# One slot less between a head's scores and its turned scores, and another place for the input loads in SyncE's order

## The chip, the core and the metric

One core of one Trainium2 chip runs the whole layer in one launch. The metric is the device time in microseconds (us) of that core. The kernel before took 1196.0 us, the median of three runs that lie between 1195.64 and 1196.52 us.

## The reference

The reference is a decoder layer for 16 batches of 256 tokens with 256 channels. It has three parts, each with a residual and a layer norm:

```python
x = _layernorm(x + _L0_attn_ref(x, A, B, W, b))          # state-space mixing
x = _layernorm(x + _L0_xattn_ref(x, ctx_1024, ctx_1024, ...))
x = _layernorm(x + _L0_ffn_ref(x, ...))                  # 16 experts, 64 tokens each

# the first part: u = x B^T, h_t = A h_(t-1) + u_t, output h W^T + b
# the second part, 16 heads of 16 channels, keys within 50 positions:
q = q * cos + _rotate_half(q) * sin
k = k * cos + _rotate_half(k) * sin
scores = jnp.einsum('bhqd,bhkd->bhqk', q, k) / np.sqrt(D_K)
scores = jnp.where(dist <= WINDOW, scores, -1e9)
p = jax.nn.softmax(scores, axis=-1)
out = jnp.einsum('bhqk,bhkd->bhqd', p, v)
```

The change touches only the first two parts. The third part (a router, a choice of 64 tokens for each expert, and the expert products) stays as it is.

## The kernel before

**Phases.** `program` runs `mixing` (the first two parts, for all 16 batches), then `routing`, then `experts`. `mixing` fills about the first 520 us. It is written by hand for five engines, each with its own list of work; they meet only through semaphores. There is no scheduler: each engine does its own list strictly in the order in which the code writes it.

**Steps and slots.** Every engine runs the same sequence of steps `i` from -2 (SyncE from -1) to 17. In step `i` the 16 heads of batch `i` go through 16 slots `t` = 0 to 15, and the projections of neighbouring batches are placed in fixed slots between them. The table `DELAY` tells which batch a projection works on: U and Y (the state-space part) are two batches ahead of the heads, so step `i` computes U of batch `i + 2`; X, K, Q and V are one ahead; O, OX and R (the output projection and what follows) are two behind.

**One head.** In slot `t` TensorE makes the scores of head `t` (`heads`, L460). VectorE adds the mask and keeps each row's negated maximum (`maxima`, L740, tile `nmax`). After four heads TensorE turns the maxima (`turn_maxima`, L472, in slots 1, 5, 9, 13), ScalarE keeps them in `nmaxT` (L633), and SyncE copies them with two DMAs into row 96 of `q_stack` (L281). `LAG` slots after the scores TensorE computes the turned scores with that row as a seventh part (`turned_heads`, L486 and L488, tile `scoreT`), and ScalarE takes the exponential (L622). Every fourth slot TensorE multiplies four heads' probabilities with the values (`gather`, L505). VectorE copies out the sums (L788), ScalarE and GpSimd invert them (L640, L642, L386 to L391), and VectorE multiplies (L793, tile `attnT`).

**SyncE's list.** SyncE issues nearly all DMAs of this phase, in one list. For each batch: 24 copies of 64 KB that put the high and low parts of k and q into the operand stacks (`stack`, L298), 8 small copies of maxima (`maxima`, L281), one store of 256 KB (`x_rows<-x2cur`, L336), and three loads of 256 KB (`load_x`: `xin` L246 and `xT` L247; `load_c`: `cT` L250). Before the first k copy of low parts it waits for GpSimd's `low_k` (L373).

**What reads the loads.** `xT` of batch `i + 2` is the operand of U in slot 5 of step `i` on TensorE. `xin` of the same batch is read by GpSimd as `xb` (L405), near the start of step `i`. Both wait for one semaphore, `x_in`, which counts both DMAs. `xin` and `xT` have two buffers each, used by batches in turn. GpSimd's list in a step is: `inverse` (three instructions, group -4), `xb`, `rope_k`, `raw_k`, `rope_q`, `inverse` (group -3), `raw_q`, `low_k`, `low_q`, then the other two `inverse` groups and the deviations of the two layer norms.

Of the kernel before, what the change touches and what calls it, by code (L numbers as in the profile page):

```python
# [38 lines left out]
WINDOW = 50  # L39
SPAN = P + WINDOW  # L40
FIRST = P - WINDOW
LAG = 10
HID = 128
NE = 16
CAP = 64
# [58 lines left out]
def mixing(nc, dram, keep):  # L104
# [5 lines left out]
    with ExitStack() as ctx:  # L110
# [72 lines left out]
        xb_ready = sem("xb_ready")  # L183
# [30 lines left out]
        def uses(it, name, before=0):  # L214

            return it.lin(1, 1 - DELAY[name] - before)
# [18 lines left out]
        def group(t, lag):  # L235

            return (t - lag) // HG
# [5 lines left out]
        @block.sync  # L243
        def _(sp):
            def load_x(par, b):
                sp.dma_start(xin[par][:], dram["x"][b].rearrange("(t p) d -> p t d", p=P)).then_inc(x_in[par], 16)  # L246
                sp.dma_start(xT[par][:], dram["xT"][b].rearrange("(k p) s -> p k s", p=P)).then_inc(x_in[par], 16)  # L247

            def load_c(par, b):
                sp.dma_start(cT[par][:], dram["cT"][b].rearrange("(k p) s -> p k s", p=P)).then_inc(c_in[par], 16)  # L250

            sp.dma_start(wb[:], weight("mix_BT")).then_inc(const_in["wb"], 16)
            load_x(0, 0)
            sp.dma_start(ww[:], weight("mix_WT")).then_inc(const_in["ww"], 16)
            load_c(0, 0)
            sp.dma_start(wk[:], weight("WkT")).then_inc(const_in["wk"], 16)
            sp.dma_start(cos[:], dram["cos"]).then_inc(const_in["rope"], 16)
            sp.dma_start(sin[:], dram["sin"]).then_inc(const_in["rope"], 16)
            sp.dma_start(wq[:], weight("WqT")).then_inc(const_in["wq"], 16)
            load_x(1, 1)  # L260
            sp.dma_start(wv[:], weight("WvT")).then_inc(const_in["wv"], 16)
            sp.wait_ge(wo_zeroed, 1)
            for q in range(HG):
                sp.dma_start(wo[32 * q:32 * q + DH, :, :], wo_rows[q]).then_inc(const_in["wo"], 16)
            sp.dma_start(wo[DH:DH + 1, 0, :], dram["bo"].partition_broadcast(1)).then_inc(const_in["wo"], 16)
            sp.dma_start(rw1[:], weight("rw1")).then_inc(const_in["rw1"], 16)
            sp.wait_ge(fixed_set, FIXED)

            def met():

                sp.sem_inc(sp_met, 1)

            def maxima(it, g):

                if has(it, g):
                    sp.wait_ge(nmax_kept, it.lin(NG, g + 1))
                    met()
                    par = (it.r + (g < 0)) % 2
                    f = 2 * (g % NG)
                    for a in range(2):  # L280
                        sp.dma_start(q_stack[par][TOP:TOP + 1, a, f:f + 2, :].bitcast(F32),  # L281
                                     nmaxT[g % 2][HG * a:HG * a + HG, :].bitcast(F32)).then_inc(nmax_in[g % 2], 16)

            def stack(it, half, which, kind):

                part, landed = (high, high_ready) if kind == "high" else (low, low_ready)
                par = (it.r + 1) % 2
                sp.wait_ge(landed[which], it.lin(1, 2))
                met()
                f = slice(4 * half, 4 * half + 4)  # L290
                for c in range(3):
                    if PARTS[which][c] == kind:
                        for a in range(2):
                            rows = slice(STACK * a + DH * c, STACK * a + DH * c + DH)
                            dst = q_stack[par][rows, a, f] if which else k_stack[par][rows, f]
                            p = 64 * a + 32 * half
                            src = part[which][p:p + 32].rearrange("p f s -> p (f s)")
                            sp.dma_start(dst.rearrange("d (k f) s -> d k (f s)", f=KT).bitcast(F32),  # L298
                                         src.bitcast(F32)).then_inc(stacked[half][which], 16)

            def step(it):
                maxima(it, -1)
                if it.batch(3):
                    sp.wait_ge(ready["U"], uses(it, "U", 1))
                    met()
                    sp.wait_ge(xb_ready, it.lin(1, 2))
                    met()
                    load_x((it.r + 1) % 2, it.lin(1, 3))
                if it.batch(2):
                    if it.at_least(0):  # L310
                        sp.wait_ge(ready["V"], uses(it, "V", 1))
                        met()
                    load_c(it.r % 2, it.lin(1, 2))
                maxima(it, 0)
                if there(it, "K"):
                    if it.at_least(1):
                        sp.wait_ge(scoreT_ready, it.lin(NH, -NH // 2))
                    stack(it, 0, 0, "high")
                    stack(it, 0, 0, "low")
                    stack(it, 0, 1, "high")  # L320
                maxima(it, 1)
                if there(it, "Q"):
                    stack(it, 0, 1, "low")
                    if it.at_least(1):
                        sp.wait_ge(scoreT_ready, it.lin(NH, 0))
                    stack(it, 1, 0, "high")
                maxima(it, 2)
                if there(it, "Q"):
                    stack(it, 1, 0, "low")
                    stack(it, 1, 1, "high")  # L330
                    stack(it, 1, 1, "low")
                if there(it, "O"):
                    sp.wait_ge(x2_ready, it.lin(1, -1))
                    sp.wait_ge(ready["OX"], uses(it, "OX"))
                    met()
                    sp.dma_start(dram["x2"][bass.ds(it.lin(S, -2 * S), S), :].rearrange("(t p) d -> p t d", p=P),  # L336
                                 x2cur[:]).then_inc(x2_kept, 16)

            for i in (-1, 0, 1):
                step(Iter(0, i, 4))  # L340
            with sp.Fori(0, 2) as j:
                for r in (2, 3, 4, 5):
                    step(Iter(j, r, 4))
            for i in range(10, 18):
                step(Iter(0, i, 4))
            sp.wait_ge(x2_kept, 16 * NB + 1)

# [89 lines left out]
        def _(pe):  # L437
# [53 lines left out]

            def gather(it, t):

                g = group(t, 15)
                if has(it, g):
                    vpar = (it.r + (g < 0)) % 2
                    pe.wait_ge(probs_ready, it.lin(NH, HG * (g + 1)))
                    pe.wait_ge(freed["V"], it.lin(1, 1 if g >= 0 else 0))
                    if has(it, g + 2):
                        pe.wait_ge(nmax_kept, it.lin(NG, g + 3))  # L500
                    else:
                        pe.wait_ge(attnT_ready, it.lin(NG, g - 1))
                    for k in range(TT):
                        for q in range(HG):
                            mm = nc.tensor.matmul(attn[g % 2][32 * q:32 * q + 32, k * FIRST:k * FIRST + SPAN],  # L505
                                                  vp[vpar][:, k, HG * (g % NG) + q, :],
                                                  probsT[g % 2][:, 2 * (q // 2) + k, q % 2, :],
                                                  start=(k == 0), stop=(k == TT - 1), skip_group_check=True)
                    mm.then_inc(attn_ready, 1)
# [19 lines left out]
            def step(it):  # L529
                fill = it.fixed and it.i == -1  # L530
                for t in range(NH):
# [1 line left out]
                    if t in (1, 5, 9, 13):  # L533
                        turn_maxima(it, t)
                    turned_heads(it, t)
                    if t in (3, 7, 11, 15):
                        gather(it, t)
                    if t == (0 if fill else 1) and there(it, "K"):
                        first_use(it, "K", "wk")
# [58 lines left out]
        def _(act):  # L598
# [35 lines left out]

            def invert_sums(it, t):

                g = group(t, 17)
                if has(it, g):
                    act.wait_ge(sums_ready, it.lin(NG, g + 1))
                    nc.scalar.activation(sums_log[:], sums[g % 2][:], ACT.Ln).then_inc(sums_log_ready, 1)  # L640
# [33 lines left out]
            def step(it):  # L674
                fill = it.fixed and it.i == -1
                for t in range(NH):
# [4 lines left out]
                        biased(it, 0)  # L681
                    if t == 1 and there(it, "X"):
                        columns(it, "X", x1T)
                    if t in (1, 5, 9, 13):
                        invert_sums(it, t)
                    if t == 4 and there(it, "Q"):
                        biased(it, 1)
# [23 lines left out]
        def _(dve):  # L711
# [68 lines left out]
            def step(it):  # L780
                for t in range(NH):
                    maxima(it, t)
                    if t % 4 == 0 and has(it, group(t, 16)):

                        g = group(t, 16)
                        dve.wait_ge(attn_ready, it.lin(NG, g + 1))
                        met()
                        nc.vector.stream_shuffle(sums[g % 2][:], attn[g % 2][:, 0:S], sums_from).then_inc(sums_ready, 1)  # L788
                    if t % 4 == 3 and it.batch(-1):

                        g = group(t, 19)
                        dve.wait_ge(inverse_ready, it.lin(NG, g + 1))
                        nc.vector.tensor_tensor(attnT[(it.r + 1) % 2][:, g % NG, :], attn[g % 2][:, 0:S], inverse[g % 2][:],  # L793
                                                ALU.mult).then_inc(attnT_ready, 1)
# [597 lines left out]
```

## Time and profile before

| | |
|---|---|
| median of three runs | 1196.0 us (1195.64 to 1196.52) |
| the profiled execution: its time | 1196.0 us |
| its span, first to last instruction | 1194.2 us |
| TensorE busy in the span | 1044.8 us (87%) |
| VectorE / ScalarE / GpSimd busy | 665.1 / 542.5 / 675.8 us |
| mean granted TensorE clock | 0.951 of full speed |

The profile is of one execution. PE is TensorE, DVE VectorE, ACT ScalarE, POOL GpSimd, and SPq the queue from which SyncE issues DMAs; L and a number is a line of the kernel. In a timeline each row is a stretch of equal instructions: start and duration in us, engine, line, operation, output<-inputs, how many (xN), and in brackets how long the engine stood idle before it and what ended that.

### The profile page before, as it was taken

How to read it: one execution, taken by the hardware profiler on the slowest of the kernel's cores; microseconds unless marked ns; L12 is line 12 of the kernel's file. 1: busy time of each engine (PE TensorE's matmuls, PEld its weight loads, DVE VectorE, ACT ScalarE, POOL GpSimd, SP SyncE). 2: the span in 40 equal slices, each digit the busy share in tenths (PEclk: the TensorE clock that was granted, in tenths of full speed). 3: DMA queues.
4: the chain of work that ended last, by engine and by line, in shares of the span. 5: the costliest groups of instructions: out<-in, count | busy, mean ns of one | idle time of the engine just before them, and what ended most of it. 6: DMA issues, size and time to landing. Idle time of an engine off the chain costs nothing.

```text
span 1194.2 us, 22663 instructions
## 1 busy us (share of the span) xinstructions
PE 1044.8 (87%) x6564; PEld 879.4 (74%) x6564; DVE 665.1 (56%) x2184; ACT 542.5 (45%) x1179; POOL 675.8 (57%) x808
## 2 busy tenths in 40 slices
PE   5799998999899998761599999999999999999990
PEld 3677776777677776540488888888888888888880
DVE  4677776777677776408344544444543444443427
ACT  1255554555455555430345545445544445444431
POOL 6366665666566665310446565565665665665453
PEclk9899999999999999965699999999999999999995
DMA  5333333333323322031434544454544554544348
GB/s 162 102 93 91 100 90 93 81 97 92 92 76 101 93 73 64 10 125 34 158 93 111 115 75 93 114 110 106 118 68 96 117 105 110 118 57 106 49 77 258
DMA packets 91203, 117.19 MB, mean 98 GB/s; under 512 B 14049, under 2 KB 66402, under 8 KB 90978
## 3 DMA queue, kind: packets, MB, share of 16 engines
q1 hardware_dynamic: 65394, 81.97, 23.1%
q0 software_dynamic: 24576, 33.57, 17.0%
q8 instruction: 42, 0.69, 0.3%
q10 hardware_dynamic: 1136, 0.51, 0.2%
q14 instruction: 55, 0.45, 0.1%
HBM read 65.41 MB, written 29.36 MB: 79 GB/s over the span
## 4 chain that ended last, share of the span: by engine, by line
PE 41%; DVE 4%; issue 3%; ACT 2%; DMA 1%; POOL 0%; ACTq 0%; DVEq 0%; SPq 0%; POOLq 0%
PE y_bank L1133 15%; PE gate_bank L1133 12%; PE value_bank L1133 12%; PE turn_bank L1143 2%; DVE w_lo L1269 2%; ACT w_hi L1201 1%; DVE hidden L1288 1%; DMA acc_rows<-y,slots_now 1%; DVE last L1312 1%; DVE stats L1319 1%; DMA raw<-in_w 1%; POOL acc_rows L1096 0%; DVE xT_lo L1274 0%; DVE mv L1323 0%; ACT y L1226 0%
## 5 line engine op out<-in xcount | busy, mean ns | idle before, releaser
L1096 POOL DMA_INDIRECT acc_rows<-y,slots_now x128 | 209.4, 1636 | 186.7 <-ACT y L1226 163.0
L1288 DVE TENSOR_TENSOR hidden<-gate,value_bank 128x512 f32<-128x512 f32 x128 | 88.0, 687 | 253.7 <-ACT gate L1235 244.7
L740 DVE CUSTOM_DVE_ANT_0 scored<-score,band 128x178 f32<-128x178 f32 x512 | 150.8, 338 | 96.5 <-PE score L460 90.8
L1235 ACT ACTIVATE gate<-gate_bank 128x512 f32<-128x512 f32 x128 | 76.6, 598 | 221.9 <-PE value_bank L1133 215.9
L1077 POOL DMA_INDIRECT rows<-x_rows,rows_now x128 | 137.2, 1072 | 60.0 <-issue 46.2
L622 ACT ACTIVATE probsT<-scoreT 128x356 f32<-128x356 f32 x256 | 119.0, 467 | 107.1 <-PE scoreT L488 103.8
L460 PE MATMUL score<-k_stack,q_stack 96*128 96x178 f32 x512 | 121.6, 321 | 32.0 <-DVE nmax L740 20.4
L1133 PE MATMUL y_bank<-w_hi,h_hi 128*128 128x256 f32 x512 | 146.6, 286 | 0.0
L1133 PE MATMUL y_bank<-w_hi,h_lo 128*128 128x256 f32 x512 | 144.4, 282 | 0.0
L1133 PE MATMUL y_bank<-w_lo,h_hi 128*128 128x256 f32 x512 | 144.0, 281 | 0.0
L386 POOL TENSOR_TENSOR inverse<-sums,rough 128x256 f32<-128x256 f32 x64 | 51.4, 803 | 140.2 <-ACT rough L642 139.7
L460 PEld LDWEIGHTS score<-k_stack,q_stack 96*128 96x128 f32 x512 | 90.9, 194 | 52.0 <-DVE nmax L740 30.9
L488 PE MATMUL scoreT<-q_stack,k_stack 97*128 97x356 f32 x256 | 115.8, 454 | 0.0
L1133 PE MATMUL gate_bank<-xT_hi,w_hi 128*128 128x512 f32 x256 | 102.7, 401 | 9.3 <-DVE xT_lo L1274 6.1
L1133 PE MATMUL value_bank<-xT_hi,w_hi 128*128 128x512 f32 x256 | 102.1, 399 | 0.0
L1133 PE MATMUL gate_bank<-xT_lo,w_hi 128*128 128x512 f32 x256 | 101.8, 397 | 0.0
L1133 PE MATMUL value_bank<-xT_lo,w_hi 128*128 128x512 f32 x256 | 101.7, 397 | 0.0
L1133 PE MATMUL value_bank<-xT_hi,w_lo 128*128 128x512 f32 x256 | 101.7, 397 | 0.0
L1133 PE MATMUL gate_bank<-xT_hi,w_lo 128*128 128x512 f32 x256 | 101.6, 397 | 0.0
L1226 ACT ACTIVATE y<-y_bank,weight_of 128x256 f32<-128x256 f32 x128 | 61.2, 478 | 80.5 <-PE y_bank L1133 74.7
L1133 PEld LDWEIGHTS y_bank<-w_lo,h_hi 128*128 128x128 f32 x512 | 96.5, 188 | 0.0
L1133 PEld LDWEIGHTS y_bank<-w_hi,h_hi 128*128 128x128 f32 x512 | 96.4, 188 | 0.1
(149 smaller groups left out, 2328.8 us busy)
## 6 DMA issues: line engine op xcount, KB each, us to landing
raw<-in_w SPq DMA_DIRECT2D x48, 512.0 KB
k_stack<-high_k SPq DMA_DIRECT2D x128, 64.0 KB, 2.2
q_stack<-high_q SPq DMA_DIRECT2D x128, 64.0 KB, 2.3
xin<-in_x SPq DMA_DIRECT2D x16, 256.0 KB, 2.8
xT<-in_xT SPq DMA_DIRECT2D x16, 256.0 KB, 3.1
cT<-in_cT SPq DMA_DIRECT2D x16, 256.0 KB, 3.6
k_stack<-low_k SPq DMA_DIRECT2D x64, 64.0 KB, 2.3
q_stack<-low_q SPq DMA_DIRECT2D x64, 64.0 KB, 2.3
```

Source lines behind the costliest of these rows:

```text
L386: nc.gpsimd.tensor_tensor(inverse[b][:], sums[b][:], rough[b][:], ALU.mult).then_inc(inverse_chain, 1)
L460: mm = nc.tensor.matmul(score[t % 2][:, q * SPAN:(q + 1) * SPAN], q_stack[par][0:TOP, t % 2, t // 2, q * P:(q + 1) * P], k_stack[par][0:TO ...
L488: nc.tensor.matmul(out, k_stack[par][0:TOP + 1, f, k * P:(k + 1) * P], q_stack[par][0:TOP + 1, :, f, k * FIRST:k * FIRST + SPAN], start=Fa ...
L622: nc.scalar.activation(probsT[g % 2][:, u % HG, :, :].rearrange("p a s -> p (a s)"), scoreT[u % 2][:, 0:2 * SPAN], ACT.Exp, scale=1.0 / DH ...
L740: op = nc.vector.tensor_tensor_reduce(scored[t % 2][:, q, :], score[t % 2][:, q * SPAN:(q + 1) * SPAN], band[:, q, :], -1.0, BIG, ALU.add, ...
L1077: nc.gpsimd.indirect_dma_start(rows[:, c, :], None, dram["x2"], bass.IndirectOffsetOnAxis(ap=rows_now[par][:, c:c + 1], axis=0)).then_inc( ...
L1096: nc.gpsimd.indirect_dma_start(dram["acc"][c], bass.IndirectOffsetOnAxis(ap=slots_now[it.r % 2][:, c:c + 1], axis=0), y[m][:], None, compu ...
L1133: mm = nc.tensor.matmul(out, a[x], b[z], start=(n == 1), stop=(n == 3 * len(pairs)))
L1143: mm = nc.tensor.transpose(turn_bank[k][:, m * P:(m + 1) * P], rows[:, CB * h + m, k * P:(k + 1) * P], ident[:])
L1226: nc.scalar.activation(y[m][:], y_bank[m % 2][:, 0:D], ACT.Copy, scale=weight_of[:, bass.ds(it.i, 1), CB * h + m]).then_inc(y_scaled, 1)
L1235: nc.scalar.activation(gate[f % 2][:], gate_bank[f % 2][:], ACT.Silu).then_inc(gate_ready, 1)
L1288: nc.vector.tensor_tensor(hidden[f % 2][:], gate[f % 2][:], value_bank[f % 2][:], ALU.mult).then_inc(hidden_ready, 1)
```

## The change

`LAG` becomes 9, so each turned head comes one slot earlier after its scores, and the work that hangs on it moves one slot earlier too: `gather` (slots 2, 6, 10, 14), the inversion of the sums on ScalarE (slots 0, 4, 8, 12), the copy of the sums (slots 3, 7, 11, 15) and the multiplication (slots 2, 6, 10, 14) on VectorE. `turn_maxima` and all projections keep their slots.

On SyncE, `load_x` is issued for batch `i + 2` in step `i` (it was batch `i + 3`), together with `load_c` at the head of the step's list, ahead of the copy of maxima of group -1. Its condition is now that V of batch `i` and `xb` of batch `i` are done. The copy of k's low parts into the second half of the stack moves from behind `maxima(it, 2)` to in front of it. SyncE's loop takes three rounds of four steps instead of two.

```diff
-LAG = 10
+LAG = 9
             def step(it):
-                maxima(it, -1)
-                if it.batch(3):
-                    sp.wait_ge(ready["U"], uses(it, "U", 1))
-                    met()
-                    sp.wait_ge(xb_ready, it.lin(1, 2))
-                    met()
-                    load_x((it.r + 1) % 2, it.lin(1, 3))
                 if it.batch(2):
                     if it.at_least(0):
                         sp.wait_ge(ready["V"], uses(it, "V", 1))
                         met()
+                        sp.wait_ge(xb_ready, it.lin(1, 1))
+                        met()
+                        load_x(it.r % 2, it.lin(1, 2))
                     load_c(it.r % 2, it.lin(1, 2))
+                maxima(it, -1)
                 maxima(it, 0)
...
                     stack(it, 1, 0, "high")
+                    stack(it, 1, 0, "low")
                 maxima(it, 2)
                 if there(it, "Q"):
-                    stack(it, 1, 0, "low")
                     stack(it, 1, 1, "high")
                     stack(it, 1, 1, "low")
...
-            with sp.Fori(0, 2) as j:
+            with sp.Fori(0, 3) as j:
...
-                g = group(t, 15)
+                g = group(t, 14)
...
-                    if t in (3, 7, 11, 15):
+                    if t in (2, 6, 10, 14):
                         gather(it, t)
...
-                g = group(t, 17)
+                g = group(t, 16)
...
-                    if t in (1, 5, 9, 13):
+                    if t in (0, 4, 8, 12):
                         invert_sums(it, t)
...
-                    if t % 4 == 0 and has(it, group(t, 16)):
+                    if t % 4 == 3 and has(it, group(t, 15)):
...
-                    if t % 4 == 3 and it.batch(-1):
+                    if t % 4 == 2 and it.batch(-1):
...
-                        g = group(t, 19)
+                        g = group(t, 18)
```

On SyncE, from the second half of one step to the loads at the head of the next, the kernel before has these rows (`x_rows<-x2cur` is the store that ends a step; ISA and REGISTER_ALU rows only compute addresses):

```order
76 L298 DMA k_stack<-high_k 16x2x512 x4
77 L276 REGISTER_ALU
78 L281 DMA q_stack<-nmaxT 1x4x128 x2
79 L298 DMA k_stack<-low_k 16x2x512 x2
80 L298 DMA q_stack<-high_q 16x2x512 x4
81 L298 DMA q_stack<-low_q 16x2x512 x2
82 L333 REGISTER_ALU
83 L336 ISA
84 L336 DMA x_rows<-x2cur 128x2x256
85 L276 REGISTER_ALU
86 L281 DMA q_stack<-nmaxT 1x4x128 x2
87 L246 ISA
```

There `xin` and `xT` follow after row 87 and are those of batch `i + 3`. In the changed kernel the same place reads:

```order
71 L298 DMA k_stack<-high_k 16x2x512 x4
72 L298 DMA k_stack<-low_k 16x2x512 x2
73 L276 REGISTER_ALU
74 L281 DMA q_stack<-nmaxT 1x4x128 x2
75 L298 DMA q_stack<-high_q 16x2x512 x4
76 L298 DMA q_stack<-low_q 16x2x512 x2
77 L330 REGISTER_ALU
78 L333 ISA
79 L333 DMA x_rows<-x2cur 128x2x256
80 L246 ISA
81 L246 DMA xin<-in_x 128x2x256
82 L247 DMA xT<-in_xT 128x2x256
```

The two low copies stand ahead of the maxima, the loads stand right behind the store, and they are those of batch `i + 2`. The maxima of group -1 come behind `cT`, at row 85.

On TensorE, slots 9 to 11 of a step in the loop read before (`score` is `heads`, `attn<-ident,nmax` is `turn_maxima`, `attn<-probsT,vp` is `gather`, `work<-wv,cT` is V):

```order
271 L472 MATMUL attn<-ident,nmax 32x128
272 L486 MATMUL scoreT<-band_bf,ident_bf 128x356
273 L488 MATMUL scoreT<-q_stack,k_stack 128x356
274 L455 REGISTER_ALU
275 L460 MATMUL score<-k_stack,q_stack 128x178 x2
276 L483 REGISTER_ALU
277 L486 MATMUL scoreT<-band_bf,ident_bf 128x356
278 L488 MATMUL scoreT<-q_stack,k_stack 128x356
279 L455 REGISTER_ALU
280 L460 MATMUL score<-k_stack,q_stack 128x178 x2
```

After the change:

```order
275 L485 MATMUL scoreT<-q_stack,k_stack 128x356
276 L452 REGISTER_ALU
277 L457 MATMUL score<-k_stack,q_stack 128x178 x2
278 L483 MATMUL scoreT<-band_bf,ident_bf 128x356
279 L485 MATMUL scoreT<-q_stack,k_stack 128x356
280 L497 REGISTER_ALU
281 L502 MATMUL attn<-probsT,vp 32x178 x8
282 L452 REGISTER_ALU
283 L457 MATMUL score<-k_stack,q_stack 128x178 x2
```

The eight products of `gather` moved from behind the scores of slot 11 to in front of them. GpSimd's list keeps its order.

## Rows read from the trace of the kernel before

**Rows 1.** Windows: one whole step; length, busy time of each engine.
```profile
261.65:290.32 28.67, 27.29 (x202) 22.51 (x201) 21.51 (x101) 15.67 (x41) 19.11 (x29) 1.00 0.35 94
```
**Rows 2.** Timeline of PE in that step, two waits and a turned head.
```profile
281.30 0.46 PE L460 MATMUL score<-k_stack,q_stack 96*128 96x178 f32 x2 [0.52 <-DVE nmax L740]
...
288.08 0.46 PE L460 MATMUL score<-k_stack,q_stack 96*128 96x178 f32 x2 [0.74 <-DVE nmax L740]
...
291.81 0.45 PE L488 MATMUL scoreT<-q_stack,k_stack 97*128 97x356 f32 x1
```
**Rows 3.** Timeline of SyncE's DMA queue (SPq), one period.
```profile
278.25 1.20 SPq L298 DMA_DIRECT2D k_stack<-low_k  x2
279.57 2.47 SPq L298 DMA_DIRECT2D q_stack<-high_q  x4
...
285.14 3.25 SPq L298 DMA_DIRECT2D k_stack<-high_k  x4
288.59 1.29 SPq L281 DMA_DIRECT2D q_stack<-nmaxT  x2
...
293.96 1.19 SPq L298 DMA_DIRECT2D q_stack<-low_q  x2
295.45 0.41 SPq L336 DMA_DIRECT2D x_rows<-x2cur  x1
296.06 1.34 SPq L281 DMA_DIRECT2D q_stack<-nmaxT  x2
297.76 0.39 SPq L246 DMA_DIRECT2D xin<-in_x  x1
298.26 0.41 SPq L247 DMA_DIRECT2D xT<-in_xT  x1
298.85 0.37 SPq L250 DMA_DIRECT2D cT<-in_cT  x1
300.74 1.24 SPq L281 DMA_DIRECT2D q_stack<-nmaxT  x2
302.44 2.54 SPq L298 DMA_DIRECT2D k_stack<-high_k  x4
306.94 1.19 SPq L298 DMA_DIRECT2D k_stack<-low_k  x2
```
**Rows 4.** Timeline of POOL over the same stretch.
```profile
296.19 1.27 POOL L405 TENSOR_TENSOR xb<-xin,b_mix 128x512 f32<-128x512 f32 x1
297.42 1.77 POOL L361 TENSOR_TENSOR rope_k<-raw_k,cos 128x512 f32<-128x512 f32 x1
...
300.49 1.29 POOL L361 TENSOR_TENSOR rope_q<-raw_q,cos 128x512 f32<-128x512 f32 x1
301.93 1.02 POOL L386 TENSOR_TENSOR inverse<-sums,rough 128x256 f32<-128x256 f32 x1 [0.15 <-ACT rough L642]
303.15 0.40 POOL L389 TENSOR_SCALAR inverse<-inverse 128x256 f32<-128x256 f32 x1 [0.20 <-POOL inverse L386]
303.64 0.73 POOL L391 TENSOR_TENSOR inverse<-inverse,rough 128x256 f32<-128x256 f32 x1
...
305.56 1.27 POOL L373 TENSOR_TENSOR low_k<-raw_k,high_k 128x512 fp32r<-128x512 f32 x1
```
**Rows 5.** The page's DMA issues: KB each, median us from issue to landing.
```profile
xin<-in_x SPq DMA_DIRECT2D x16, 256.0 KB, 2.8
xT<-in_xT SPq DMA_DIRECT2D x16, 256.0 KB, 3.1
```
**Rows 6.** SPq timeline in step 0.
```profile
42.74 0.50 SPq L247 DMA_DIRECT2D xT<-in_xT  x1
```
**Rows 7.** SPq timelines, steps 2 and 13: low copies, and the maxima behind the store.
```profile
100.90 1.20 SPq L298 DMA_DIRECT2D k_stack<-low_k  x2
...
119.67 1.32 SPq L281 DMA_DIRECT2D q_stack<-nmaxT  x2
...
427.19 1.22 SPq L298 DMA_DIRECT2D k_stack<-low_k  x2
...
444.19 1.32 SPq L281 DMA_DIRECT2D q_stack<-nmaxT  x2
```
**Rows 8.** Timelines of SPq and PE where maxima come late.
```profile
68.35 1.30 SPq L281 DMA_DIRECT2D q_stack<-nmaxT  x2
...
71.13 0.31 PE L486 MATMUL scoreT<-band_bf,ident_bf 128*128 128x356 bf16 x1 [0.54 <-DMA q_stack<-nmaxT]
```

More of the change, by code:

```diff
@@ L340, in _ @@
                 step(Iter(0, i, 4))
-            with sp.Fori(0, 2) as j:
+            with sp.Fori(0, 3) as j:
                 for r in (2, 3, 4, 5):
                     step(Iter(j, r, 4))
-            for i in range(10, 18):
+            for i in (14, 15, 16, 17):
                 step(Iter(0, i, 4))
@@ L782, in step @@
                     maxima(it, t)
-                    if t % 4 == 0 and has(it, group(t, 16)):
-                        g = group(t, 16)
+                    if t % 4 == 3 and has(it, group(t, 15)):
+                        g = group(t, 15)
                         dve.wait_ge(attn_ready, it.lin(NG, g + 1))
```

## The prediction

> **What bounds the kernel now.** I read the windows view of whole steps first. A step of the mixing phase takes 28.67 us, of which TensorE is busy 27.29; VectorE, ScalarE and GpSimd are far below [rows 1]. So TensorE sets the pace, with 1.38 us of idling in each step. The PE timeline tells where: 0.52 us before the scores of slot 11 and 0.74 us before those of slot 15, both for VectorE, which is late there from the two layer norms [rows 2]. That is what an earlier turned head could win.
>
> Then I read the timeline of SyncE's queue, because the change puts other things in its order. It is nearly a second bottleneck. From the copy of `low_k` at 278.25 to the store at 295.45 it issues 25 DMAs almost without a gap, about 0.65 us each for the copies; after the loads it waits for the maxima of slot 5, for `high_k`, and for `low_k` at 306.94, 28.69 us after 278.25 [rows 3]. It works far behind TensorE: the store "at the end of step 8" and the loads "at the head of step 9" are issued at 295.45 and 297.76, while step 9 began on TensorE at 290.32, the end of [rows 1]. Today that harms nobody, as the x loaded there is used a whole step later.
>
> Last the timeline of GpSimd: `xb` starts at 296.19 and `low_k` ends 306.83, 10.64 us of work almost without a gap: `xb`, `rope_k`, `raw_k`, `rope_q`, three `inverse`, `raw_q`, `low_k` [rows 4]. And SyncE picks up `low_k` 0.11 us later [rows 3].
>
> **The change, part by part.**
>
> *The load of x.* In step `i` SyncE now loads the x of batch `i + 2`, which GpSimd's `xb` wants in the same step `i`, before `rope_k`, and TensorE's U in slot 5. In the kernel before, `xb` of step 9 starts at 296.19, but the load would start only where the copy of maxima behind the store starts today, 296.06 [rows 3, 4]. So GpSimd must wait, and `rope_k` to `low_k` are queued behind `xb`. SyncE in turn waits for `low_k` before it can issue the 25 DMAs that stand ahead of the next loads. That is a closed circle of one step's length which did not exist before:
>
> - from the start of the `low_k` copy to the row behind the store: 17.8 us in the step shown, 18.8 in step 2 and 17.0 in step 13 [rows 3, 7]. Fourteen such stretches lie between 16.2 and 19.6, with a mean of 18.0; I take 18.0. The order of two groups in it changes, their number does not;
> - the gap before `xin` is 0.36 us where that before the maxima is 0.20 [rows 3]: plus 0.2;
> - `xT` is issued 0.5 us after `xin` [rows 3] and lands 3.1 us after its issue [rows 5]: 3.6;
> - two hand-overs of 0.1 us, from the landing to GpSimd and from GpSimd to SyncE: 0.2;
> - GpSimd from `xb` to the end of `low_k`: 10.64 [rows 4]. When it is late, VectorE has done its rotations before and stands at the multiplication behind `inverse`, so `rope_k` should take the 1.29 us of its twin `rope_q` and not 1.77: I take 10.1.
>
> The sum is 18.0 + 0.2 + 3.6 + 0.2 + 10.1 = 32.1 us for a step, against 28.7. TensorE needs 27.3, so it does not set the pace any more; it will stand about 4.8 us in each step. I checked that nothing else in the circle ends later. From `xb`'s start (zero) `inverse` is through at about 7.3, VectorE's multiplication and scan at 9, Y on TensorE at 10.5; the maxima of group 1 are kept at about 11, when SyncE wants them at 14; the layer norm of O is done near 17, and the store, which needs it, comes at 27. SyncE never waits inside the 18.0.
>
> The Trainium skill bears on the middle term. "DMA: Bandwidth & Descriptors", section "Rules for kernel authors", says to issue a DMA early and wait for it late, so that its fixed cost lies under compute; the change does the opposite for x. Its section "Anatomy of one DMA" has about 2.0 us fixed plus bytes over 436 GB/s, 2.6 us for 256 KB. By that the circle would be an estimated 31.6 us and the total 6.5 us less; the trace's 3.1 us holds two loads in a row, and I use it. On GpSimd's term, "SBUF — State Buffer", section "SBUF: two separate sides", says that a VectorE operation with two SBUF inputs holds a port pair that GpSimd shares. The 1.77 us beside a VectorE rotation and 1.29 without agree with it.
>
> How many rounds of the circle? The x of batch 2 is issued where that of batch 3 is now, `xT` at 42.74 [rows 6], landed at 45.9. GpSimd has no `inverse` in step 0, so `low_k` comes 10.1 - 2.2 = 7.9 us later, and its copy at 53.9. From there to the copy of step 13, the last step that loads an x, are 13 rounds: 53.9 + 13 x 32.1 = 471.2. In the kernel before that copy starts at 427.19 [rows 7]. The shift is 44.0 us. The two stalls of TensorE and the slower clock behind them, at the turns of its loop, are in the 427.19; TensorE now has idle time to take them in, and they are not added again.
>
> *LAG 9 and what moves with it.* The work of all engines is the same. On VectorE, copying out the sums leaves slot 8, where the first layer norm makes it late; on GpSimd `inverse` comes earlier. This would remove most of TensorE's 1.38 us. But TensorE is no longer what is waited for, so in steps 0 to 13 it is worth nothing; if the circle were gone, it would be worth up to 18 us. After step 13 it may save about a slot in the emptying of the pipeline: -1.
>
> *The maxima.* The copy of group 2 now waits behind two `low_k` copies, 1.4 us, and is wanted by the turned head at 291.8 in place of one slot later [rows 2, 3]. It would start at 290.0, end at 291.3, and a copy is usable 1.5 us after its issue ended (69.65 to 71.13) [rows 8]: 292.8, one us late. The copy of group -1 goes behind three loads, 1.5 us later. Both fall into TensorE's 4.8 us of idling in the circle: nothing added. Without that cover they cost about 1 us in a step.
>
> *SyncE's third loop round.* One more jump; the gap at a jump is small beside the spread of the 18.0. Nothing.
>
> The sum on the profiled execution, whose own time of 1196.0 us equals the median: 1196.0 + 44.0 - 1 = 1239. Routing and experts are unchanged.
>
> **The rivals.**
>
> - *The loads are in time after all, and LAG 9 does its work.* If x landed before GpSimd wants it, the 1.38 us of idling would go in 13 steps: 1196 - 18 = 1178, faster. For it speaks that the waits of slots 11 and 15 are real. It decides if SyncE reaches the load 3.6 us before 296.2, which needs SyncE to be some 4 us less behind than [rows 3] show. Nothing in the change takes DMAs off SyncE's list.
> - *Only the maxima bind.* If x came in time, but the copy of group 2 came late: from the `low_k` copy to that turned head 292.8 - 278.25 = 14.5, and from the turned head at 291.8 to the next `low_k` copy at 306.94 15.1, less up to 0.7 for the earlier `inverse` on GpSimd: 28.9 to 29.6 in place of 28.7, in 13 steps 3 to 12 us: 1199 at its lower end. Against it stands the same row as above.
> - *The circle is heavier.* The loads now stand right behind the store of 256 KB; if they queue behind its bytes, x lands up to 1 us later. With 18.8 and 10.6 for the other terms a round is 34.4 and the time 1269. I expect one of these, not all three.
>
> **How the numbers follow.** The circle of about 32 us: 0.86, its time 1239. The heavier circle, above 1255: 0.05. Only the maxima: 0.03. In time and faster: 0.06. The circle's own bounds are 17.3 + 0.2 + 3.6 + 0.2 + 9.7 = 31.0 and 18.4 + 0.2 + 4.0 + 0.2 + 10.5 = 33.3 us; times 13 this is 14 us down and 16 us up. I give 1224 to 1255. A difference of 0.2%, 2.4 us, is about what a measurement can tell here from no change. Faster has 0.06, within 0.2% has 0.02, slower 0.92.
>
> **What would show it.** In the profile after: steps of about 32 us in the windows view; GpSimd idle before `xb`, ended by the DMA of `xT` or `xin`, 5 to 8 us in each step; TensorE with about 4.8 us of idling in a step, for the most part before Y in slot 8 and the scores behind it; SyncE with the same dense stretch of 18 us, the loads right behind the store, and the end of the phase some 43 us later. It would be wrong if GpSimd did not wait at `xb`, if a step stayed below 30 us, or if the dense stretch of SyncE grew shorter once TensorE paces it no more. The first would refute the circle, the other two its size.

## The result: 3.7% slower, and where the profile after shows it

The changed kernel takes 1240.8 us, the median of four runs (1233.1 to 1242.8), against 1195.8 us for the kernel before in the same comparison. The ratio is 1.0366, with a 95% interval from 1.0321 to 1.0411. 1239 was forecast. The profiled execution took 1240.8 us, its span is 1239.0 against 1194.2.

The windows view of step 8, which was 28.67 us long [rows 1], now reads (length; busy time of PE, PEld, DVE, ACT, POOL; granted clock; DMA share, GB/s), and below it step 12 for the clock:

```profile
291.02:323.17 32.15, 27.91 (x203) 22.36 (x202) 22.22 (x102) 15.63 (x41) 18.41 (x29) 1.00 0.32 84
...
420.98:454.36 33.38, 28.51 (x202) 23.67 (x201) 20.79 (x100) 15.31 (x41) 18.59 (x29) 0.95 0.31 82
```

The first row is 3.5 us longer than [rows 1], and TensorE idles 4.2 us in it, in place of 1.4. The timeline of SyncE's queue from the copy of `low_k` on is the counterpart of [rows 3]:

```profile
312.33 1.20 SPq L298 DMA_DIRECT2D k_stack<-low_k  x2
...
321.78 1.77 SPq L298 DMA_DIRECT2D k_stack<-low_k  x2
323.73 1.31 SPq L281 DMA_DIRECT2D q_stack<-nmaxT  x2
325.18 2.61 SPq L298 DMA_DIRECT2D q_stack<-high_q  x4
327.91 1.19 SPq L298 DMA_DIRECT2D q_stack<-low_q  x2
329.39 0.41 SPq L333 DMA_DIRECT2D x_rows<-x2cur  x1
330.15 0.41 SPq L246 DMA_DIRECT2D xin<-in_x  x1
330.65 0.45 SPq L247 DMA_DIRECT2D xT<-in_xT  x1
```

From the copy of `low_k` at 312.33 to the store at 329.39 SyncE issues 25 DMAs with hardly a pause, and x is issued 17.8 us after 312.33. GpSimd's timeline, the counterpart of [rows 4], shows the other half of the circle, before and behind that stretch:

```profile
302.28 1.27 POOL L402 TENSOR_TENSOR xb<-xin,b_mix 128x512 f32<-128x512 f32 x1 [6.93 <-DMA xT<-in_xT]
303.51 1.27 POOL L358 TENSOR_TENSOR rope_k<-raw_k,cos 128x512 f32<-128x512 f32 x1
304.86 1.61 POOL L365 TENSOR_TENSOR raw_k<-rope_k,rot_k 128x512 f32<-128x512 f32 x1
...
307.66 0.72 POOL L383 TENSOR_TENSOR inverse<-sums,rough 128x256 f32<-128x256 f32 x1
...
310.97 1.26 POOL L370 TENSOR_TENSOR low_k<-raw_k,high_k 128x512 fp32r<-128x512 f32 x1
...
333.71 1.26 POOL L402 TENSOR_TENSOR xb<-xin,b_mix 128x512 f32<-128x512 f32 x1 [6.42 <-DMA xT<-in_xT]
```

GpSimd stands 6.9 us before `xb`, for the load of x. From `xb` to the end of `low_k` it takes 9.95 us (302.28 to 312.23), and 0.1 us later SyncE goes on. Once around, from `xb` to `xb`, is 31.4 us here. `rope_k` takes 1.27 us where it took 1.77 [rows 4].

The waits view of the phase (0 to 580 us; engine, tile and line, what it waited for: total us, times, longest) has a row that the kernel before did not have, the first of these:

```profile
POOL xb L402 <- DMA xT<-in_xT: 92.3, 14, 11.9
PE scoreT L483 <- DMA q_stack<-nmaxT: 32.5, 27, 2.8
PE work L515 <- DVE state L802: 23.5, 15, 3.2
PEld work L515 <- DVE state L802: 25.5, 14, 3.5
```

Fourteen waits, one for each x that is loaded inside a step. TensorE's idling is turned heads waiting for their copied maxima, and Y waiting for the state of VectorE, itself behind GpSimd's `inverse`. The matmuls' waits for VectorE's `nmax` [rows 2] are all but gone (0.4 us between 84 and 480 us). The page's DMA rows, the counterpart of [rows 5], are each 0.2 us slower:

```profile
xin<-in_x SPq DMA_DIRECT2D x16, 256.0 KB, 3.0
xT<-in_xT SPq DMA_DIRECT2D x16, 256.0 KB, 3.3
```

### The profile page after: what moved, and what is told of

The parts are those of the page before. It is cut to its first block and busy times, and to the rows that moved or that the text cites. A ratio compares the mean times of both kernels' runs of the same rounds, so it can differ in the third digit from the quotient of the medians.

```text
span 1239.0 us, 22698 instructions
## 1 busy us (share of the span) xinstructions
PE 1058.1 (85%) x6564; PEld 886.8 (72%) x6564; DVE 668.3 (54%) x2184; ACT 542.9 (44%) x1179; POOL 667.4 (54%) x808
## 5 line engine op out<-in xcount | busy, mean ns | idle before, releaser
L457 PE MATMUL score<-k_stack,q_stack 96*128 96x178 f32 x512 | 127.0, 332 | 14.9 <-issue 7.9
L485 PE MATMUL scoreT<-q_stack,k_stack 97*128 97x356 f32 x256 | 118.7, 465 | 0.0
L483 PE MATMUL scoreT<-band_bf,ident_bf 128*128 128x356 bf16 x256 | 85.6, 334 | 32.8 <-DMA q_stack<-nmaxT 32.5
L383 POOL TENSOR_TENSOR inverse<-sums,rough 128x256 f32<-128x256 f32 x64 | 47.1, 735 | 93.5 <-ACT rough L639 93.5
```

Of the source, the lines that this page charges most:

```text
L383: nc.gpsimd.tensor_tensor(inverse[b][:], sums[b][:], rough[b][:], ALU.mult).then_inc(inverse_chain, 1)
L457: mm = nc.tensor.matmul(score[t % 2][:, q * SPAN:(q + 1) * SPAN], q_stack[par][0:TOP, t % 2, t // 2, q * P:(q + 1) * P], k_stack[par][0:TO ...
L483: nc.tensor.matmul(out, ident_bf[:], band_bf[:, k, :].unsqueeze(1).to_broadcast([P, 2, SPAN]), start=True, stop=False)
L485: nc.tensor.matmul(out, k_stack[par][0:TOP + 1, f, k * P:(k + 1) * P], q_stack[par][0:TOP + 1, :, f, k * FIRST:k * FIRST + SPAN], start=Fa ...
```

## The experiments

Two theories stood against each other. **The circle:** x is loaded in the step that needs it, `rope_k` to `low_k` are queued behind `xb` on GpSimd, and the next load is queued behind `low_k`'s copy and 24 further DMAs on SyncE. **The maxima:** with LAG 9 and later copies, turned heads wait for them, and this costs the time. All ratios below are against the kernel before, on the same chip. Where x is loaded one step ahead again, SyncE's loop has two rounds again too.

**The load alone, on the kernel before.** LAG stays 10; only SyncE's loads change.

```diff
 # kernel before, SyncE's step and loop
-                maxima(it, -1)
-                if it.batch(3): ... load_x((it.r + 1) % 2, it.lin(1, 3))
                 if it.batch(2):
+                        ... load_x(it.r % 2, it.lin(1, 2))
                     load_c(it.r % 2, it.lin(1, 2))
+                maxima(it, -1)
-            with sp.Fori(0, 2) as j:
+            with sp.Fori(0, 3) as j:
```

> The kernel before with LAG 10, where only the loads of x move: batch i + 2 in step i, at the head of SyncE's list, with the three rounds of SyncE's loop. Theory (the circle): a step takes 32 us as in the changed kernel, GpSimd waits before xb in some 14 steps, 1236 to 1244 us. Rival (LAG 9 or the later copies of maxima are needed for the loss): near the kernel before, 1194 to 1202 us.

Measured: 1231.3 us (1229.6 to 1239.2), ratio 1.0298 (1.0257 to 1.0340). The move of the loads brings some 36 of the 44 us without anything of LAG 9. GpSimd's waits view, 84 to 460 us:

```profile
POOL xb L402 <- DMA xT<-in_xT: 53.7, 12, 6.3
```

The theory holds in kind; the size is 5 us under the range that I had given. The circle is there with a mean round of 31.5 us, where the changed kernel has 32.4. The intervals of the two ratios overlap a little, so whether LAG 9 and the other moves make the circle worse is not shown.

**LAG 9 alone.** The changed kernel, with SyncE's whole list as before.

```diff
 # changed kernel, SyncE's step: back to the kernel before
+                maxima(it, -1)
+                if it.batch(3): ... load_x((it.r + 1) % 2, it.lin(1, 3))
                 if it.batch(2):
-                        ... load_x(it.r % 2, it.lin(1, 2))
                     load_c(it.r % 2, it.lin(1, 2))
-                maxima(it, -1)
...
-                    stack(it, 1, 0, "low")
                 maxima(it, 2)
                 if there(it, "Q"):
+                    stack(it, 1, 0, "low")
```

> The changed kernel with SyncE's whole list as before: only LAG 9 and what moves with it on TensorE, ScalarE and VectorE. Theory: TensorE's waits for VectorE in slots 11 and 15 go (1.38 us in a step), the copy of group 2 is just in time for its turned head, 1178 to 1186 us, 1181 the likeliest. Rival (the turned head one slot earlier waits for its maxima): 1196 to 1210 us, with 1 us of waiting for nmaxT in each step.

Measured: 1180.3 us (1172.5 to 1185.9), ratio 0.9869 (0.9839 to 0.9899). It beats both kernels, the one before by 1.3%, clear of the interval. One step in the windows view, and TensorE's waits from 84 to 440 us:

```profile
248.80:275.98 27.18, 27.00 (x200) 22.45 (x201) 22.05 (x101) 15.40 (x41) 18.27 (x29) 1.00 0.36 98
```

```profile
PE score L460 <- issue: 3.3, 1, 3.3
PE scoreT L486 <- DMA q_stack<-nmaxT: 2.2, 5, 0.8
PE score L460 <- DVE nmax L740: 0.6, 2, 0.4
```

TensorE is busy 27.00 of 27.18 us, and the waits for VectorE of [rows 2] are gone but for 0.6 us, as the working of LAG 9's worth had it. (The profiled execution was the fastest of the four, 1172.5 us; it shows one stall at the turns of TensorE's loop, where those of the kernel before and of the changed kernel show two.)

**x one step ahead again, at the changed place.**

```diff
 # changed kernel, SyncE's step
+                if it.batch(3):
+                    ... load_x((it.r + 1) % 2, it.lin(1, 3))
                 if it.batch(2):
                     ...
-                        load_x(it.r % 2, it.lin(1, 2))
                     load_c(it.r % 2, it.lin(1, 2))
                 maxima(it, -1)
```

> The changed kernel, but SyncE loads x of batch i + 3 in step i again, at the changed place (right behind the store, ahead of the copy of maxima of group -1). Theory (the circle: GpSimd's xb waits for an x loaded in the same step, and SyncE waits for GpSimd's low_k): the wait for in_xT before xb (92.3 us in 14 times in the changed kernel) is gone and the phase is no longer paced by it. What is late next are the copies of maxima behind the two low copies and behind the three loads: some 28.3 us for a step, 1190 us in all (1182 to 1198). Rival (LAG 9 and the late copies of maxima cost the time): nothing that it names is changed, so 1235 to 1242 us.

Measured: 1200.9 us (1187.7 to 1202.6, ten runs), ratio 1.0001 (0.9973 to 1.0029). The 44 us are gone with the step of the load alone, and GpSimd no longer waits for `xT` before `xb`. The time is 3 us above the range that I had given, so the price of the later maxima was put too low: it is 16 us behind LAG 9 alone, and the other moves in SyncE's list are what differs. In the same window TensorE shows

```profile
PE scoreT L486 <- DMA q_stack<-nmaxT: 15.5, 15, 1.7
```

**The circle opened at its other end.** The load stays late; GpSimd does `xb` after `low_q`.

```diff
 # changed kernel, GpSimd's step
-                if there(it, "U"):   ... xb   # ahead of rope_k
...
                     lower(it, 1)
+                if there(it, "U"):   ... xb
```

> The changed kernel, with GpSimd's xb moved behind low_q in its list; the loads stay where the change put them, one step later than before. Theory: the load is as late as before, but what made a circle of it is that rope_k to low_k are queued behind xb. With xb behind them only U on TensorE needs the x in that step, and nothing on the way to low_k needs U: the circle is open, 1188 us (1180 to 1200). Rival (the load is simply too late for whoever needs it, U on TensorE too): U waits, and 1225 us or more remain.

Measured: 1200.8 us (1195.0 to 1206.7), ratio 1.0030 (1.0008 to 1.0052). x comes no earlier in SyncE's list and 40 us are won, so it is the queue behind `xb` that makes the late load dear. U on TensorE does not suffer: the view of TensorE's waits from 84 to 440 us has none for `in_xT`. The time lies 0.8 us above my range, equal to the run before it, with waits for maxima of the same kind:

```profile
PE scoreT L483 <- DMA q_stack<-nmaxT: 11.6, 16, 1.5
```

**One more operation in the circle, and at the same place without a circle.**

```diff
 # changed kernel, and kernel before; GpSimd's step
+                    nc.gpsimd.tensor_tensor(spare[:], xin[par][:], b_mix..., ALU.add)
                     nc.gpsimd.tensor_tensor(xb[:], xin[par][:], b_mix..., ALU.add)
```

> The changed kernel with one more addition of 1.27 us on GpSimd (its result is not used) between the arrival of x and xb. Theory (a circle through xb, low_k, SyncE's 25 DMAs and the loads): every round is 1.27 us longer, 13 to 14 rounds, +16 us over the changed kernel: 1257 us (1253 to 1261). Rival (a wait in a row of others, with slack behind it): +0 to +5.

Measured: 1257.5 us (1252.3 to 1263.4), ratio 1.0518 (1.0476 to 1.0561): 16.7 us over the changed kernel by the medians. That is in the range, but the trace bears out only a part of the working, "every round is 1.27 us longer". In the profiled execution, the fastest of the four, GpSimd's part of a round grew by 1.2 us, but SyncE's was 0.4 us shorter, so the mean round grew by 0.7 and that run by 11.5 us; it also shows one stall at the turns of TensorE's loop in place of two. Why SyncE's part was shorter is open.

> The kernel before with the same addition of 1.27 us on GpSimd at the same place (its result is not used). Theory: there is no circle there; the x is a step early, the maxima have over 2 us of slack, and GpSimd waits over 2 us for ScalarE behind low_q. +0 to +4 us: 1196 to 1201. Rival (GpSimd's stretch from xb to low_k bounds this kernel too): +16, 1212.

Measured: 1204.6 us (1200.4 to 1209.1), ratio 1.0052 (1.0031 to 1.0073), 6 us. That is more than I had said, but not one addition for each step. In the steady steps it costs nothing, as the windows view of step 8 shows, against 28.67 in [rows 1]:

```profile
267.35:296.04 28.69, 27.28 (x203) 22.50 (x201) 21.75 (x101) 15.66 (x42) 20.55 (x30) 1.00 0.35 94
```

In the profiled execution, 8.3 us longer than that of the kernel before, the mixing phase ends only 2.4 us later. The other 5.9 us lie behind it, where the code is the same: TensorE waits once for the first rows that are gathered for the experts, and this wait is longer. Before, and with the addition:

```profile
PE turn_bank L1143 <- DMA rows<-x_rows,rows_now: 10.6, 1, 10.6
```

```profile
PE turn_bank L1145 <- DMA rows<-x_rows,rows_now: 17.8, 1, 17.8
```

The changed kernel with the addition has 14.2 us there, every kernel without it 10.4 to 10.9. So the addition, or the new tile `spare` that it writes, costs something outside the phase too; why is open. Inside the phase it costs 2.4 us, within my +0 to +4, mostly in the first steps (the first scores come 1.2 us later). That nothing hides GpSimd there is my reading of it.

**The loads three DMAs earlier.** x is issued ahead of two low copies and the store.

```diff
 # changed kernel, SyncE's step
-                        load_x(it.r % 2, it.lin(1, 2))     # head of step i
...
                     stack(it, 1, 1, "high")
+                if it.batch(3):
+                    ... load_x((it.r + 1) % 2, it.lin(1, 3))
                     stack(it, 1, 1, "low")
```

> The changed kernel, with the two loads of the same x put three DMAs earlier in SyncE's list: ahead of q's two low copies of the second half and of the store, 2.3 us of SyncE's issuing. Theory (circle of 32.4 us in the profile of the changed kernel): a round is 2.3 us shorter, and up to 0.3 us more as the loads do not stand behind the store's bytes: 30 us, 13 rounds, 1208 us (1203 to 1214), with GpSimd still waiting for xT before xb. Rival (x is late or it is not, and a few DMAs do not matter): 1236 us or more.

Measured: 1213.7 us (1210.4 to 1215.6), ratio 1.0123 (1.0100 to 1.0145): 27 us won by three places. SyncE's queue, and GpSimd's `xb`:

```profile
295.96 1.20 SPq L298 DMA_DIRECT2D k_stack<-low_k  x2
...
311.24 0.40 SPq L246 DMA_DIRECT2D xin<-in_x  x1
311.73 0.41 SPq L247 DMA_DIRECT2D xT<-in_xT  x1
312.26 1.21 SPq L298 DMA_DIRECT2D q_stack<-low_q  x2
313.75 0.41 SPq L337 DMA_DIRECT2D x_rows<-x2cur  x1
...
325.79 0.56 SPq L298 DMA_DIRECT2D k_stack<-low_k  x1
```

```profile
315.08 1.77 POOL L406 TENSOR_TENSOR xb<-xin,b_mix 128x512 f32<-128x512 f32 x1 [4.18 <-DMA xT<-in_xT]
```

From `low_k`'s copy to `xin` it is 15.3 us in place of 17.8, and this round is 29.8. The mean of thirteen rounds is 30.3 in place of 32.4, which is 27 us in all. The gain of three places in the queue comes once in every round, as the circle wants it. Of the 6 us above the likeliest value most are GpSimd's: `xb` takes 1.77 us here, and its part of a round has a mean of 10.55 us in place of 10.14. The rival is refuted.

**Which of SyncE's other moves costs.** LAG 9 with the list of before, and in it one move each.

```diff
 # first: LAG 9 alone, SyncE's step
+                    stack(it, 1, 0, "low")
                 maxima(it, 2)
                 if there(it, "Q"):
-                    stack(it, 1, 0, "low")
 # second: LAG 9 alone, SyncE's step
-                maxima(it, -1)
                 if it.batch(3): ... load_x(...)
                 if it.batch(2): ... load_c(...)
+                maxima(it, -1)
```

> LAG 9 with the kernel before's list on SyncE, and in it only the move of k's low copies ahead of the maxima of group 2. With LAG 9 alone the maxima of group 2 land about 0.6 us ahead of their turned head; the move puts 1.4 us ahead of them. Theory A (this move costs the most of the 20 us by which the loads one step ahead at the changed place fall behind LAG 9 alone, as the late turned head of slot 1 holds up K, Q and so low_k): 13 steps of 0.8 us, 1190 us (1186 to 1196). Theory B (the loads ahead of the maxima of group -1 cost the most): under 1184 us here.

Measured: 1200.0 us, ratio 1.0015 (0.9989 to 1.0041), or 17 us over LAG 9 alone by the ratios, and above both ranges that I had given.

> LAG 9 with the kernel before's list on SyncE, and in it only the copy of maxima of group -1 moved behind the three loads (x still of batch i + 3). With LAG 9 alone these maxima land about 1.3 us ahead; behind the loads they are issued 1.5 us later and land up to 1 us slower. Theory A: the turned head of slot 5 waits, but it comes behind K and Q, so low_k is not held up and VectorE and GpSimd catch up: 1181 to 1187 us, 1184 the likeliest. Theory B: 1190 us or more here.

Measured: 1196.3 us, ratio 0.9987 (0.9964 to 1.0010), or 14 us over LAG 9 alone, where theory B had 1190 or more. So neither theory held as I put it. Each move by itself eats LAG 9's whole gain, and both together (the run with x ahead) cost no more, 16 us. The waits of TensorE from 84 to 440 us, of the first and of the second:

```profile
PE scoreT L486 <- DMA q_stack<-nmaxT: 12.3, 10, 2.3
```

```profile
PE scoreT L486 <- DMA q_stack<-nmaxT: 8.7, 8, 2.6
```

That both make turned heads wait is shown. That the effects do not add has a reason that I only argue: TensorE held up at the one place comes later to the other, whose maxima are then in time. Both traces also show two stalls at the turns of TensorE's loop where that of LAG 9 alone, its fastest run, shows one, and a step with such a stall takes 32 to 34 us in these three traces, where most others take 27 to 29. How much of the 14 to 17 us is this, and where the rest goes, is open.

**TensorE's loop written out, with LAG 9 alone.**

```diff
 # LAG 9 alone, TensorE's list
-            with pe.Fori(0, 3) as j:
-                for r in (2, 3, 4, 5):
-                    step(Iter(j, r, 4))
-            for i in (14, 15, 16, 17):
+            for i in range(2, 18):
                 step(Iter(0, i, 4))
```

> LAG 9 with the kernel before's list on SyncE (1180 us), and TensorE's loop of three rounds written out as straight code; the other engines keep their loops. Theory: TensorE's two idle times of 3.3 to 4.1 us that the profile puts down to issue at the turns of its loop go, and the half clock behind them with its 1.5 us: 1170 us (1166 to 1174). Rival: the stall is one of all engines' loops, or straight code is fetched no faster: 1178 us or more.

Measured: 1172.3 us (1168.9 to 1179.1), ratio 0.9806 (0.9773 to 0.9839), the fastest of all. No matmul waits on issue between 84 and 440 us any more. In the profiled executions the mixing phase ends 4.0 us earlier than with LAG 9 alone, whose trace holds one such stall of 3.3 us. By the medians it is 8 us, but the two intervals meet at 0.984, so the size is not firm.

## Why the prediction was right, and which of its steps missed

**The circle.** The step forecast as 32.1 us has a mean of 32.4 in the thirteen rounds between the copies of `low_k` at 53.4 and 474.5. By its parts, as means over those rounds in the timelines: from the copy of `low_k` to `xin` 18.2 us (18.2 was forecast); from there to `xb`, 4.0 us (3.7 with the hand-over); `xb` to the end of `low_k` 10.1 (10.1). Two things stand behind these means that the sum did not have.

One is the landing: xin and xT land 0.2 us later than in [rows 5]. The prediction named the store's bytes ahead of the loads as a risk, and the runs speak against it. With the load alone the loads follow the store at the same 0.77 us, and the page of that run has what the kernel before has:

```profile
xin<-in_x SPq DMA_DIRECT2D x16, 256.0 KB, 2.8
xT<-in_xT SPq DMA_DIRECT2D x16, 256.0 KB, 3.0
```

And with the loads ahead of the store `xT` still takes 3.3 us. What slows the landing stays open.

The other is the turn of TensorE's loop. The prediction did not add it again, as TensorE had idle time to take it in. That step failed. The two rounds that hold a turn are 34.5 and 33.8 us long, and the other eleven have a mean of 32.1, which is the forecast (in them the later landing is offset by 0.3 us less on SyncE). So the turns cost 4 us, about the whole of what the thirteen rounds are too long. They do not cost it through TensorE alone: around TensorE's stall SyncE's issues are long too. The first two rows are SyncE's, 0.6 us for each DMA elsewhere, the last is TensorE's, all from the round that starts at 212.41:

```profile
221.87 3.12 SPq L298 DMA_DIRECT2D k_stack<-low_k  x2
...
226.60 3.56 SPq L298 DMA_DIRECT2D q_stack<-high_q  x4
```

```profile
227.44 0.43 PE L457 MATMUL score<-k_stack,q_stack 96*128 96x178 f32 x2 [4.14 <-issue]
```

GpSimd's 10.1 us came partly by luck. `rope_k` lost its 0.5 us as forecast, and the first `inverse` 0.3 us, but `raw_k` takes 1.61 us in the row above where the kernel before has 1.27, which offsets that.

**The rounds.** The first copy came at 53.4 (forecast 53.9), the fourteenth at 474.5 (forecast 471.2), so the shift there is 47.3 us where I had 44.0. The end of the phase gave back 2.5 us, more than the 1 us that I had taken: the span grew by 44.8. The two errors, +3.3 and -1.5, offset each other in part, which is luck, and why 1239 came so close.

**LAG 9 and the maxima** are hidden, I said, under TensorE's idling. In the profile after, turned heads wait 32.5 us in all for their maxima, and this is inside the 4.2 us per step; the load alone costs 36 us and all of it 44. Whether the difference of some 8 us is theirs, the intervals do not tell, so "nothing added" is neither confirmed nor refuted. Alone, LAG 9 was worth 16 us by its ratio, where "up to 18" stood. The two rival cases, sized from the same rows, can be set beside the runs in which x comes in time: 1178 for "in time, and LAG 9 works" (measured 1180.3 with SyncE's old list) and 1199 at its lower end for "only the maxima bind" (measured 1200.9 with the new one). The second came near by luck, as its mechanism was too narrow: I priced the low copies, and left the loads ahead of group -1 at nothing but a sentence; each of them costs 14 to 17 us alone.

**The place of the waits.** GpSimd before `xb`: 5 to 8 us in each step were forecast, and ten of the fourteen waits are that long; the first is 11.9 and three are 2.5 to 4.7. TensorE idles 4.2 us in place of 4.8, but not "for the most part before Y": turned heads make it wait longer, 32.5 us of the phase against 23.5. Of the three signs of being wrong none came: GpSimd waits, the shortest of the thirteen rounds is 30.3 us, and SyncE's dense stretch is as long as before.

**Early issue, late wait.** The Trainium skill, "DMA: Bandwidth & Descriptors", section "Rules for kernel authors", asks for an early issue and a late wait; the runs with x a step ahead and in its own step agree, 1200.9 against 1240.8 us. The 2.0 us and 436 GB/s that the prediction takes from this page's "Anatomy of one DMA" are stated there for DMAs that GpSimd issues. These are SyncE's, and where the estimate from it was 2.6 us, `xin` took 3.0 and `xT` 3.3. The same page of the Trainium skill, section "Issuing engines are not separate DMA queues", says that the time in which a sequencer initiates a DMA is usually small beside the DMA itself. For the loads of 256 KB it is small here, 0.4 us beside 3.0. For the copies of 64 KB it is 0.6 us beside the 2.2 of this row:

```profile
k_stack<-high_k SPq DMA_DIRECT2D x128, 64.0 KB, 2.2
```

These issues follow each other in one queue, so 25 of them took 18 of the 32 us of a round, and three fewer of them between the two ends won 27 us.

## What to carry to other kernels

When a load moves from "one step ahead" to "this step", do not ask when the step begins on the engine that computes, but where the issuing queue really is: read its timeline and count the DMAs ahead of the load. Then follow what is queued behind the consumer, and whether that leads back to the same queue; if it does, one round's length is the new step, and it can be added up from rows of the old profile. And of a change made of several parts, try the parts: here one part alone made the kernel 1.3% faster, and with its companions it was 3.7% slower.

## What the hardware showed that I had not expected

- TensorE's granted clock fell more often. It stood at full speed in [rows 1] and, in the kernel before, fell between 84 and 440 us only behind the two stalls at the loop's turns. In the changed kernel five of six steps measured have a mean of 0.95, as the second windows row above, with a stretch at 1.2 GHz. In each of these five that stretch begins right behind a wait of 1.8 to 2.4 us, before Y or a turned head (2.40 us up to 442.21 in step 12). But a wait of 1.95 us before Y in step 8 left the clock at 1.00, so a wait of this length does not always bring the fall. TensorE is busy 28.5 us in step 12 in place of 27.3; as it waits for the circle anyway, this probably costs nothing.
- The issue of one DMA on SyncE's queue, mostly 0.4 us for the loads and 0.6 for the small copies, is at times 1.3 us and more (`xT` at 298.31 took 1.37 us). It comes among loads and among copies, and in the kernel before as well, where two of `xT`'s issues took 1.4 us. It holds up everything that is queued behind it.
- The turn of TensorE's loop, once every four steps, cost 2.9 to 4.3 us of idling ended by issue where it showed, in one or two of the turns of each trace. Writing the loop out removed it.
